# A new merge order of the instruction streams on four engines, in a two-layer Mamba, attention and expert kernel

### Which function is being tuned?

```python
def step(h, inp):                      # selective scan, both directions, 16 states
    u_t, dt_t, B_t, C_t = inp
    h = jnp.exp(dt_t[:, :, None] * A) * h + (dt_t * u_t)[:, :, None] * B_t[:, None, :]
    return h, jnp.einsum('bds,bs->bd', h, C_t)
...
yf = _layernorm(yf + x, fwn_w, fwn_b)
yb = _layernorm(jnp.flip(yb, 1) + x, fwn_w, fwn_b)
y = yf + yb
ff = jax.nn.relu(y @ ff_W1 + ff_b1) @ ff_W2 + ff_b2
return _layernorm(ff + y, fin_w, fin_b)
...
h = jax.nn.silu(_tlin(x, w1_w, w1_s)) * _tlin(x, w2_w, w2_s)
h = jax.nn.gelu(_tlin(h, h1_w, h1_s), approximate=False)
h = jax.nn.gelu(_tlin(h, h2_w, h2_s), approximate=False)
return _tlin(h, w3_w, w3_s)
...
probs = jax.nn.softmax(jnp.where(causal, scores, min), axis=-1)
y = jnp.einsum('bhrqk,bkhd->bqhrd', probs, v)
```

### Which lines change?

The strings that give the order of the streams are replaced, for all four engines in the sections of the body (`ORDER`) and for TensorE, ScalarE and VectorE in the first section (`TURN_ORDER`; that of GpSimd there is the same). The numbers of steps of each stream are the same. No instruction is added, removed or resized; the banks that products take in PSUM follow from the new order.

```diff
--- before.py
+++ after.py
@@ -233,26 +233,26 @@
 
 ORDER = dict(
     PE=(
-        "xxxxxxuxrxxruxrxhrurhxrhruhxxrrrruhxrrhhurhruxrrruhxruxxrxxhxrxhxurrxhxrrrrrxrrrrrrrrrrrhruhhruhrhurrrruhrrrrr"
-        "urru"),
+        "xxxxxuxxrxxruxrxhrrxhrurhuxxhrxrrurxhrhrrurxuhhrrurruxxxrxhxhrxhuxrrxhrrrrrrurrrrrrrrrrhrhhuhrurhurxrrhrrrrrru"
+        "rxru"),
     ACT=(
-        "uxxxxuuxxxuuxurruuxuruhruuxruhxxrrhuhuuxxxruurxruruuhuhruuruhurururuuururuuxurhxuuuhxxruhxuxrhururrhxruuuruhrx"
-        "ruururrrrrrrrrxxrrhhrhuurhururuuruxrrruuururruuhurru"),
+        "xxxuuuxxuxuxxuurruuurhuxuxrxurxhruruuuuxrrhuuhruuruuhuxuxrhruuxuxrrhuuuururururxuuuhxhruhrxuhuxrxxrurrruxxrhru"
+        "ruxrrrhruxrrruuuuurrhrrhruhurhuuururrurhuurrrrruruur"),
     DVE=(
-        "uxxurxxxuuguuuxxuuuuuxuxuuruxururxuuxhururuuxuuuhuhuruuhuxuuurruuuurruuxuhuguuuuuuuuuhuuxuhuuuuuuruuuhuuuuuhrr"
-        "ruxguxuuurrrruhruuxxuxxuurrxhxuuruuxrurrururrrxrrruhrrurrurruhuuurxhhhuuuuurruuuhururguruuuuruuuuururuurruuuuu"
-        "uruurhuuru"),
+        "uxuuxxxurxuxxguuuuuuuuxuxuururxuuxuhrxuuxruuuuuuuuuhrruhuuruhuxuuxruuururuuuuxuuhgruruuuuuuruuuxuuhhuuruuxuuur"
+        "uuugrhruuuuhuuxhuuxrruuxxuuruxhxruuuruxururrurruururxrrruruhrxrrurrhuuuhuhururhuruuughuuuruuuruururhruuuuruuur"
+        "uuurrruuur"),
     POOL=(
-        "rrurxruuuxxuxruuxurruuuurruuurrxxrxuuxxruuxuuuuruuuuuuxurrrurruxruuxuuxxrrxurxruxruxruxxruxxrrxuururrrrrrruuxu"
-        "urururururuurrururxrrrrruruuuruuuu"))
+        "ruuxruxrururruxxxrrruxrurxxxurrurrxxuruuuuuuuxuuuxuuuuuruxuurxxruruuxxuruuuxuxrruuxrxxururrrrxxuuurrurrruuuxru"
+        "ruruuururuuurrrrrrurruxurrruururur"))
 TURN_ORDER = dict(
     PE=(
-        "hthttttuththutuuuthththuutthttthtuuhthuuhuhuhuhhhhtuu"),
+        "uttttttttththtttthhtuthuthhuuthhuuuhuhuhhthuhuhhuuhuu"),
     ACT=(
-        "uhututuhtuuutuuuthtututuuuuhuutuuhtuuuuuutuuhhuuuuuuuuutuhhtuhhuuuuuutuuhhuuuuuuuhuuuttuthhutuuhhuuu"),
+        "utttututtutthutttttutuhtuhuuuuhtuuuhuuhhhuuhuuuututuuuuuuuuuuuuuhuuhuhuuuhhuuuhuuhuuuuhhuuuuuuuuuuuu"),
     DVE=(
-        "tutuhuuuuhuguuutuuuthuuutuuuuuuutuuuuuutuuuuutuhuguuuuutuutuuuuuhuuuuhuuututuuthuttuuutuuuuuhuhutuuuuuguuuuuut"
-        "uuuuuuhuuuuuuhhuuuuuuuuhuuuuuuuuuuguhuuuuhhuuuuuhuuuuuhuuu"),
+        "tuutuutututtuttuuhuututututhtutuuuthuuguhuuuuutuuthuuuuuuuuhhuuuuuguuuhuuuuthuhuuuuuuuuuuuuuuuuuuuuuuuguuuuuuu"
+        "hhuuuuuuuhuhuuuuuuuuuhuuuuhuuuuuhuuuuuhuuuguuuuuuuuuuuuuuu"),
     POOL=(
         "uuuuuuuuuuuuuuuuuuuuuuuuuuuuuuuuuuuuuuuuuuuuuuuuuuuuuuuuuuuuuuuu"))
```

### Where does the old version spend its time?

How to read it: one execution, slowest core, us unless ns; L and a number is a source line. 1 busy time by engine, 2 the same in 40 slices (tenths; PEclk the granted TensorE clock), 3 DMA queues, 4 the chain that set the end, 5 groups by cost and what they waited for, 6 DMA issues and landing times. The chain is left out here.

```text
span 1864.2 us, 24264 instructions
## 1 busy us (share of the span) xinstructions
PE 1635.7 (88%) x8352; PEld 765.6 (41%) x8352; DVE 1468.0 (79%) x2032; ACT 1099.5 (59%) x1474; POOL 750.1 (40%) x601
## 2 busy tenths in 40 slices
PE   3454588999999999999998999899998998899888
PEld 1120134444444445443544445344544444444545
DVE  2999798789996999789997999799988998631514
ACT  3544486568745786569746785578746872452132
POOL 0555454435533453435533453435534453300102
PEclk7655699999998999999999999999999999999999
DMA  7999998678856794778766794779667794400000
GB/s 192 241 248 234 257 236 202 180 183 201 200 144 159 185 233 130 188 187 206 191 153 172 194 241 102 199 177 227 170 154 191 192 229 113 109 0 0 1 7 6
DMA packets 107886, 309.17 MB, mean 166 GB/s; under 512 B 15971, under 2 KB 32245, under 8 KB 107765
## 3 DMA queue, kind: packets, MB, share of 16 engines
q1 hardware_dynamic: 93556, 279.32, 61.9%
q10 hardware_dynamic: 14208, 28.32, 4.7%
HBM read 287.67 MB, written 19.92 MB: 165 GB/s over the span
## 5 line engine op out<-in xcount | busy, mean ns | idle before, releaser
L1531 POOL TENSOR_TENSOR sb_hc<-sb_hst,sb_crep 128x512 f32<-128x512 f32 x512 | 654.2, 1282 | 880.5 <-DVE sb_hst L1259 623.2
L1259 DVE TENSOR_TENSOR_SCAN sb_hst<-sb_ring,ps_in 128x512 f32<-128x512 f32 x512 | 620.1, 1211 | 20.9 <-ACT sb_ring L947 16.0
L947 ACT ACTIVATE sb_ring<-sb_ring,sb_A 128x512 f32<-128x512 f32 x512 | 345.8, 713 | 211.8 <-DMA sb_ring<-spread_dram 189.7
L1251 DVE TENSOR_TENSOR ps_in<-sb_ring,ps_brow 128x512 f32<-128x512 f32 x512 | 354.9, 693 | 30.6 <-DMA sb_ring<-spread_dram 18.3
L924 ACT ACT_TABLE_LOAD x230 | 295.1, 1283 | 13.6 <-DVE sb_xd L1310 3.2
L858 PE MATMUL ps_pair<-sb_mix,sb_ew 128*128 128x512 f32 x512 | 250.4, 623 | 6.6 <-DVE sb_g L1348 2.7
L637 PE MATMUL ps_y<-sb_hc,sb_const 128*32 128x512 f32 x1024 | 149.8, 659 | 64.3 <-POOL sb_hc L1531 54.7
L799 PE MATMUL ps_pair<-sb_g,sb_h 128*128 128x512 f32 x320 | 160.6, 625 | 21.9 <-ACT sb_mix L1105 15.4
L787 PE MATMUL ps_pair<-sb_h,sb_g 128*128 128x512 f32 (+3 forms) x512 | 164.4, 452 | 8.2 <-DVE sb_nmax L1400 4.3
L858 PEld LDWEIGHTS ps_pair<-sb_mix,sb_ew 128*128 128x128 f32 x512 | 94.1, 196 | 147.0 <-issue 103.1
L878 PEld LDWEIGHTS ps_pair<-sb_ew,sb_eh 128*128 128x128 f32 x1024 | 120.4, 192 | 21.3 <-issue 18.4
(11 more groups left out here) (208 smaller groups left out, 1890.7 us busy)
## 6 DMA issues: line engine op xcount, KB each, us to landing
sb_ring<-spread_dram SPq DMA_DIRECT2D x512, 512.0 KB, 6.0
spread_dram<-sb_dd ACTq DMA_DIRECT2D x32, 512.0 KB, 6.6
sb_brep<-cut_dram ACTq DMA_DIRECT2D x16, 256.0 KB, 7.4
sb_crep<-cut_dram ACTq DMA_DIRECT2D x16, 256.0 KB, 8.0
sb_xtok<-in_L_attn_x_dram SPq DMA_DIRECT2D x8, 256.0 KB, 4.8
sb_ew<-in_L_ffn_w_dram SPq DMA_DIRECT2D x2, 1024.0 KB, 12.3
out_dram<-sb_yy ACTq DMA_DIRECT2D x8, 256.0 KB, 5.1
sb_h<-in_L_ffn_h_w_dram SPq DMA_DIRECT2D x1, 1024.0 KB, 7.9
```

The lines of the kernel that those rows point to most:

```text
L947: act.activation(ring[:, n % RING, 0, :], ring[:, n % RING, 0, :], ACT.Exp, scale=A[d][:, g:g + 1]).then_inc(sem["dA"], 1)
L1251: dve.tensor_tensor(ps_in[n % 2][:], ring[:, n % RING, 1, :], ps_brow[:], ALU.mult).then_inc(sem["dbu"], 1)
L1259: dve.tensor_tensor_scan(hst[:, HST_SLOT[n], :], ring[:, n % RING, 0, :], ps_in[n % 2][:], 0.0, ALU.mult, ALU.add).then_inc(sem["scan"], 1)
L1531: pool.tensor_tensor(hc[:, n % 6, :], hst[:, HST_SLOT[n], :], crep[n // NU][:], ALU.mult).then_inc(sem["hc"], 1)
```

### How long did it take before?

| | |
|---|---|
| time, median of 3 runs (lowest to highest) | 1865.98 us (1863.38 to 1866.83) |
| the profiled execution: its own time / span in the trace | 1865.98 us / 1864.2 us |
| TensorE (PE) busy | 1635.7 us, 88% |
| VectorE (DVE) busy | 1468.0 us, 79% |
| ScalarE (ACT) busy | 1099.5 us, 59% |
| GpSimd (POOL) busy | 750.1 us, 40% |
| table loads of ScalarE | 230, 295.1 us |
| DMA | 309.17 MB, mean 166 GB/s |

### Faster or slower?

The edit cost 2.5% of the run time.

The kernel with the new order took 1913.59 us (median of 4 runs, 1910.77 to 1915.0) against 1865.15 us (1863.38 to 1866.83): a ratio of 1.025, 95% interval 1.0224 to 1.0276, which makes it 47 us slower (48 us between the two medians). The forecast was 1861 us, range 1846 to 1879.

A forecast was written before the change was run, and what follows sets the result against it. TensorE was taken to bound the body and DMA the first section. The attention gain and second-variance loss cancel, leaving about 0.7 us won in each of seven sections, 5 us together: 1861 us, range 1846 to 1879.

The forecast's parts named there:

- In the body TensorE is the limit: Body: TensorE busy 210.45 of 220 us at clock 1.00; any order can win only about 9.5 us idle per 220.
- The first section is limited by DMA: First section: DMA share 1.02 and 1.01, bytes unchanged; bringing the turned weights forward should win only a few us.
- Between the first two attention rounds: Turned score rounds: two reductions before them, none between, let ScalarE finish softplus and table load earlier; 0.5 to 1 us won per section.
- The wait of the last variance for its square: Last variance: its wait, 11.0 us in 7, stays, because the x step now put before it is empty.
- The second variance loses its reduction: Second variance: the reduction that stood before it is gone; about 1 us lost per section, cancelling the attention gain.
- The orders of VectorE and ScalarE: Fit of both engines' new orders: rows can't price it; put at about 0.7 us won in each of seven sections.
- The strongest way to the slower side: Four engines fit less well; second variance and two unfilled rounds each expose 1 to 1.5 us per section: 1880 us; slower 0.34.

### Why was the prediction wrong?

The prediction said 1861 us, 5 us faster; the measured time was 1913.59 us, 47 us slower. The main cause is ScalarE's order in attention: two more scan decays stand ahead of the exponential of round 2, and they wait for their loads. TensorE's stretch from round 2 to round 5, 11.02 us in every section before, took 11.5 to 17.2 us in seven sections, 26.5 us more in sum. With the decays of this place put behind rounds 2 and 4, and nothing else changed, the ratio fell from 1.025 to 1.0105, 27 of the 47 us, and this stretch took 11.02 us again in every section. The same fault put alone into the kernel before made it 0.7% slower (1881.37 against 1868.63 us). That is 13 us and not 27: in most sections there the decays waited less for their loads.

Point by point:

- *In the body TensorE is the limit, and its idle time, about 9.5 us per 220 us, is all that an order can win.* Right about what there is to win. But the idle time that is left bounds only the gain; a bad order has no such bound. TensorE fell from 210.45 to 204.49 us busy per 220 us.
- *The first section is limited by DMA, so the turns brought forward win only a few us.* Right. The second section's first product began at 204.2 us against 204.0, and with the first section's old order put back the kernel took 1914.73 us, the same.
- *Between the first two attention rounds 0.5 to 1 us per section is won, because nothing stands between them any more, two reductions stand ahead, and ScalarE finishes its softplus and table load earlier.* The order was misread: in the new string one reduction stands ahead of round 0 and one between the rounds, as in the old one. The gain was there all the same, by luck as far as this reason goes, and larger: the stretch from the turned maxima to round 2 was 1.6 us shorter in the sections of the body, and the wait for that exponential, 14.3 us in sum, was gone. In a kernel with the late decays already repaired and TensorE's order left alone, the last step of the experts (the scaling of the output on VectorE, its store on ScalarE) was moved back to its old place, and the wait returned, 11.2 us in sum: it was the wait of the first exponential for VectorE's output step, which the change had moved ahead. The trace before showed it as 2.52 us of idle before this exponential with the table already loaded, up to the end of the output step.
- *The wait of the last variance for its square stays.* Right: 11.0 us in 7 before, 9.1 us in 6 after, some 1.5 us each.
- *The second variance loses its reduction, about 1 us per section.* The wait appeared, 0.78 us. It didn't set the time: with the reduction put back, the new order otherwise kept, the kernel took 1914.51 us. The wait moved to where the reduction was taken from.
- *The orders of VectorE and ScalarE can't be priced by rows and bring 0.7 us per section.* This step failed, and it is the one that decided. Part of it could have been priced. ScalarE's order had changed from one decay to three between the softplus and the exponential of round 2. In the trace before, ScalarE was there 0.62 us early, and a decay takes 0.72 us: two more are up to 1.44 us, so an estimate of 0.8 us per section even if each load was there. With the two decays put ahead in the kernel before, the section in which no decay waited lost 0.48 us (three decays back to back took 1.95 us). By this one section the decays alone would cost some 3 us over seven sections (an estimate), and the waits for loads, with the lower clock behind them, the rest of the 26.5. What the loads add was harder to see ahead. A ring slot becomes free when the scan six units earlier is done. In the section where the stretch took 17.2 us, the load for the decay of unit 57 was issued at about 1197 us, when VectorE had ended the scan of unit 51, and took 9.6 us to land, beside other transfers of that moment (the window from 1196 to 1198 us of the kernel after, issues with us to landing):

```profile
sb_ring<-spread_dram SPq DMA_DIRECT2D x1, 512.0 KB, 9.6
sb_crep<-cut_dram ACTq DMA_DIRECT2D x1, 256.0 KB, 10.9
```

  VectorE needs 1.85 us for a drive and a scan, so 9.6 us are five of its units, and by this estimate a decay in a ring of six can stand only about one unit ahead of the scan. ScalarE came to decay 57 at 1204.77 us, when VectorE was in the scan of unit 54. It waited 1.88 us.
- *The strongest way to the slower side gave 1880 us, by 1 to 1.5 us at two places in each section, the second variance and the two rounds with nothing between them.* By its own terms that is 14 to 21 us, 1880 to 1887 us. It had the direction right, but not the place: the first wait was 0.78 us and set no time, and the two rounds do have a reduction between them. The late exponential of round 2 was in neither. It made the next round start up to 3.4 us later, and the one behind that up to 2.8 us more, because TensorE ran the round behind it at the lower clock: granted clock 0.50 for 6.3 us, score products 3.78 us instead of 1.98.

That queues are served in strict order is also what the Trainium skill says ("PSUM — Partial Sum Buffer", section "Engine vs sequencer instructions": those of ScalarE, VectorE and GpSimd are strict FIFO). By that rule a decay without its data holds the exponential behind it, whose scores are ready; the trace agrees, 1.88 us of wait for a load directly ahead of it.

What the other 20 us are is only partly known. Some 4 us (ratio 1.0105 to 1.0085, intervals overlapping) may go with one scan that VectorE does ahead of the last scaling, 0.85 us per section in the trace. The rest lies before the attention rounds, between the first output product of a section and the turning of the maxima: this takes 3.6 us more in a section of the body, and only 1.0 of them is a reduction that was moved there. It is spread over several waits: in one section of the body TensorE waits 3.86 us there against 1.67 before, 0.78 of them at the second variance, 0.83 for the bank of a query product, 0.57 at a projection and 1.06 (0.54 before) for VectorE's maxima. Filling the first (a reduction put back before the second variance) or halving the second (a drive of VectorE put behind the convolution) changed nothing there, as another wait took its place, and moving the output step back changed 0.2 us. What sets the pace of this stretch was not isolated; VectorE, which ends three of these four waits, is the likely engine.

### What carries over to other kernels?

When an order of several engines changes, find for each engine what now stands between an input becoming ready and the operation that the busiest engine waits for, and set its durations against the slack that the old trace shows there (here 0.62 us against up to 1.44 us). Count how far ahead of the consumer a ring's producer is asked to run; more than the ring's depth less the units that pass while a load lands is a wait for a transfer in the middle of a strict queue, and whatever stands behind it pays. The idle share of the bottleneck bounds what a new order can win, not what it can lose.

### What did the runs show of the hardware that was not expected?

- In a body where TensorE is over 90% busy, a single wait could be followed by the lower clock: behind 3.47 us of idle, the wait for the late exponential, the granted clock was 0.50 for 6.3 us, so that this wait cost 6.2 us in all. In the other sections the round behind the wait ran at a granted clock of 0.52 (3.12 us of wait), 0.67 (3.09 and 2.89 us, a mean of both levels) and 1.00 (2.67 and 2.49 us). The length of the wait alone does not decide: with two of the decays moved behind round 2, the round behind the wait ran at 0.70, 0.69 and 0.70 after 1.98, 2.10 and 2.08 us of idle, and at 1.00 after 2.38 us. The Trainium skill ("TensorE: Matmul & The Clock Gate", section "What's actually happening") has the clock at one of two levels according to how busy the array has been; the trace agrees, with 0.50 in this stretch and 1.00 in the body of the kernel before.
- A change of ScalarE's table cost one load of 1.28 us (mean of 230 loads: 1283 ns) and no more than 0.02 us around it: softplus from 1173.37 us, 0.60 us, load from 1173.98, decay from 1175.28. The Trainium skill ("ScalarE: Activation LUTs", section "What ACT_TABLE_LOAD costs") gives the same 1283 ns for the load, and with it a drain of about 1380 ns, 2.66 us in all; no run here shows this second part, and the measurement decides: 1.3 us.
